# Row b_t as second load, key rows copied part by part, and the leaky step in two operations

## The chip, the cores and the metric

The kernel runs on all 8 cores of one Trainium2 chip. Every core takes four of the 32 graphs and all the weights; the cores don't exchange anything. The metric is the time on the device, in microseconds, of the slowest core.

## The reference

Each graph has 256 nodes with 128 features and a sparse weighted adjacency. It goes through four layers, each with a layer norm and a ReLU before it and a residual around it. Cut to what matters:

```python
h = relu(layernorm(x))                       # layer 0: gated graph layer
f_hom = norm * (adj @ (norm * (h @ theta)))  # norm = (row sums + 1e-6) ** -0.5
gate = sigmoid(h @ W_t + b_t)
x = x + elu(gate * f_hom + (1 - gate) * (h @ W_h))
x = x + softplus(xn @ W_self + (I - A_norm) @ xn @ W_neigh)      # layer 1
x = x + silu(rmsnorm((epsilon*h + adj @ h) @ W1 + b1)) @ W2 + b2  # layer 2
feat = h @ fc_w + fc_b                       # layer 3: 8 heads of 128 features
logits = q + k.T + (1 - adj) * -1e9          # q, k: one number per node and head
attn = softmax(leaky_relu(logits, 0.01))
x = x + sigmoid((attn @ feat) @ fp_w + fp_b + h)
```

## The kernel before, in words

The program is written engine by engine: SyncE, GpSimd, ScalarE, VectorE and TensorE each have a list of steps in a fixed order, and semaphores tie them together. The four graphs are at different layers at the same time, so that the lists interleave their steps. Nothing is planned while it runs: a step that has to wait holds everything behind it on its engine.

A step has the graph `p` as its first argument. For layer 0, the adjacency of a graph and its normed rows are transposed on TensorE (`adj_transpose`, `transpose0`) and evacuated by ScalarE (`adj_evac`, `relu_ht0`). `project(p, r)` multiplies them with the three weights theta, W_h and W_t side by side (`w_proj`) and adds b_t by a product of a matrix of ones with `bt_pad`, which is zero but for row 0. It waits for `i_proj`, the semaphore of four loads. Then comes `hop0(p)`, the product with the adjacency. ScalarE issues the loads of these weights itself: theta, (table load), W_h, W_t, W_self, and b_t only behind the first layer norm's `log_var(0, 0)` and `rstd(0, 0)`. GpSimd zeroes `bt_pad` and the matrix `ident` at its start, and counts `p_const`. The x and adjacency loads of all graphs, and the other weights, are issued by SyncE. TensorE has small products without a use in its list, `keep_warm`.

The last layer works in units of two heads, so a graph has four units, and the whole core 16. The attention logits are a product of small width: a column holds the query part and ones, a row the key part and ones. To keep precision in bf16 each number is split in three parts: `logits_high` (ScalarE), `logits_rest`, `logits_mid` and `logits_low` (VectorE) write them to `qk_cols[p]`. From there SyncE copies the three parts of the keys with `keys(p)` into `key_rows[p % 2]`, three small DMAs from SBUF to SBUF. `scores(p, u, i)` on TensorE waits for all three when it comes to a graph's first unit. A unit then goes on:

- `row_minimum` (VectorE): scores plus mask, written to `S`, with the row's minimum; one for each half `i` of the rows
- `leaky` (VectorE): the small `nm` from the minima, and then one operation over the whole unit, 128x1024, of both heads
- `exp` (ScalarE), four for a unit, `k` from 0 to 3; `k // 2` is the head. The one with `k == 0` waited for `leaky_ready`
- `reciprocal` (VectorE), `normalise` (GpSimd, or VectorE for the last two units), `turn_weights` (TensorE transposes), `et_evac` (ScalarE, some on VectorE), `attend` (TensorE, into `ps_o`)

`head_features` and `g_evac` make the features of all heads. At the end of a graph, `final_in`, `final_sigmoid` and `final_out` follow, and SyncE's `store`.

Of the kernel before, what the change touches and what calls it, by code (L numbers as in the profile page):

```python
# [14 lines left out]
def four_layer_gnn_kernel(nc, x, adj, theta, w_h, w_t, b_t, gamma, beta, w_self, w_neigh, epsilon,  # L15
# [4 lines left out]
    ALU = mybir.AluOpType  # L20
# [14 lines left out]
    SLOPE = 0.01  # L35
# [14 lines left out]
    C_ADJ, C_0, C_1, C_ZH, C_Z, C_3, C_QK = range(1, 8)  # L50
# [5 lines left out]
    with ctx:  # L56
# [23 lines left out]
        bt_pad = sb("bt_pad", [P, D])  # L80
# [82 lines left out]
        S = [sb(f"S{i}", [P, 2, HALVES, N]) for i in range(RING)]  # L163
# [98 lines left out]
        @block.sync  # L262
        def _(sp):
            def load(dst, src, semaphore):
                sp.dma_start(dst, src).then_inc(semaphore, LOADED)  # L265

            def row(vector):
                return vector.rearrange("(a n) -> a n", a=1)

            def load_graph(p):  # L270
                load(x_in[p][:, :, :], x_v[p], x_loaded[p])
                load(A[p][:, :, :], adj_v[p], adj_in[p])

            load_graph(0)
            load_graph(1)
            load_graph(2)
            load_graph(3)
            for k, vector in enumerate((gamma, beta)):
                load(short_rows[k:k + 1, :], row(vector), i_short)
            for k, vector in enumerate((q_w, k_w)):  # L280
                load(short_rows[2 + k:3 + k, :], vector.rearrange("d a -> a d"), i_short)
            load(short_rows[4:4 + HB, :], b1.rearrange("(b p) -> b p", p=P), i_short)
            load(short_rows[4 + HB:4 + 2 * HB, :], rms_w.rearrange("(b p) -> b p", p=P), i_short)
            load(short_rows[4 + 2 * HB:4 + 2 * HB + HEADS, :], fc_b.rearrange("(h e) -> h e", e=P), i_short)
            load(w_l1[:, D:2 * D], w_neigh, i_l1)
            load(w1_sb[:, :], w1, i_w1)
            load(rmsw_rows[:, :], row(rms_w).to_broadcast([P, HID]), i_w1)
            load(fc_sb, fc_w, i_heads)
            load(fp_sb[:, :, 0:D], fp_w.rearrange("(h e) d -> e h d", e=P), i_heads)
            load(fpb_rows[:, :], row(fp_b).to_broadcast([P, D]), i_heads)  # L290
            load(w2_sb[:, :, :], w2.rearrange("(b p) d -> p b d", p=P), i_mlp)
            load(b2_rows[:, :], row(b2).to_broadcast([P, D]), i_mlp)
            load(eps_col[:, :], epsilon.to_broadcast([P, 1]), i_scalars)
            load(qkb_sb[:, 0:1], row(q_b), i_scalars)
            load(qkb_sb[:, 1:2], row(k_b), i_scalars)

            def mark_rows(i):

                sp.wait_ge(p_pick, 1)
                sp.wait_ge(p_rows, i + 1)  # L300
                for h in range(HEADS):
                    load(key_rows[i][h:h + 2 * GROUP + 1:GROUP, h, :], ones_bf[:, :], keys_ready[i])

            def keys(p):

                sp.wait_ge(p_rows, p % 2 + 1)
                sp.wait_ge(qk_split[p], 3)
                if p >= 2:

                    sp.wait_ge(scored, 2 * UNITS * (p - 1))  # L310
                for part in range(3):
                    load(key_rows[p % 2][ROWS + part:ROWS + part + 1, :, :],
                         qk_cols[p][GROUP * part + HEADS:GROUP * part + 2 * HEADS, :], keys_ready[p])

            def store(p):
                sp.wait_ge(result_ready, p + 1)
                load(out_v[p], x_in[p][:, :, :], stored)

            for i in range(2):
                mark_rows(i)  # L320
            for p in range(GRAPHS):
                keys(p)
            for p in range(GRAPHS):
                store(p)
            sp.wait_ge(stored, LOADED * GRAPHS)

        @block.gpsimd
        def _(pool):
            def prep_const():
                pool.memset(bt_pad[:, :], 0.0)  # L330
                pool.memset(ident[:, :], 0.0).then_inc(p_const, 1)
                pool.memset(ones[:, :], 1.0)
                pool.memset(ones_bf[:, :], 1.0).then_inc(p_pick, 1)
                pool.wait_ge(p_const, 1)
                pool.affine_select(out=ident[:, :], in_=ident[:, :], compare_op=ALU.not_equal, fill=1.0,  # L335
                                   base=0, pattern=[[-1, P]], channel_multiplier=1).then_inc(p_const, 1)

# [165 lines left out]
        def _(act):  # L503
# [9 lines left out]
            def load_b_t():  # L513
                act.wait_ge(p_const, 1)
                act.dma_start(bt_pad[0:1, :], b_t.rearrange("(a n) -> a n", a=1)).then_inc(i_proj, LOADED)

            def load_w_self():
                act.dma_start(w_self_sb[:, :], w_self).then_inc(i_l1, LOADED)

            def table_log_exp():  # L520
                act.preload_act_table_set("natural_log_exp_and_others")  # L521
# [20 lines left out]
            def log_var(p, norm):  # L542

                moments, guard = ((2, ln_guard), (8, ln_guard_sq), (10, ln_guard), (12, ln_guard))[norm]
                act.wait_ge(moments_ready[p], moments)
                act.activation(lv[p][:, :], mv[p][:, :, 1], ACT.Ln, bias=guard[:, 0:1]).then_inc(rstd_ready[p], 1)
# [125 lines left out]
            def exp(p, u, k):  # L672

                n = UNITS * p + u
                if k == 0:
                    act.wait_ge(leaky_ready, n + 1)
                scores_ = S[n % RING][:, k // 2, k % 2, :]
                ins = act.activation(scores_, scores_, ACT.Exp, bias=nm[n % RING][:, k:k + 1], scale=-1.0,  # L678
                                     accum_out=sm[n % RING][:, k:k + 1])
                if k == 3:  # L680
                    ins.then_inc(exp_ready, 1)
# [12 lines left out]
                act.activation(ZH[p][:, :, :], ZH[p][:, :, :], ACT.Sigmoid).then_inc(sigmoid_ready, 1)  # L694

            load_theta()
            table_log_exp()
            load_w_h()
            load_w_t()
            load_w_self()  # L700
            log_var(0, 0)
            rstd(0, 0)
            load_b_t()
            adj_evac(0)
            relu_ht0(0)
            degree_logs(0)
# [258 lines left out]
        def _(dve):  # L965
# [319 lines left out]
            def leaky(p, u):  # L1285

                n = UNITS * p + u
                b = n % RING
                dve.wait_ge(minimum_ready, 2 * n + 2)
                dve.scalar_tensor_tensor(out=nm[b][:, :], in0=mx[b][:, :], scalar=SLOPE, in1=mx[b][:, :],  # L1290
                                         op0=ALU.mult, op1=ALU.min)
                flat = S[b][:, :, :, :].rearrange("p j i n -> p (j i n)")
                dve.scalar_tensor_tensor(out=flat, in0=flat, scalar=SLOPE, in1=flat, op0=ALU.mult, op1=ALU.min)\  # L1293
                    .then_inc(leaky_ready, 1)

            def reciprocal(p, u):
                n = UNITS * p + u
# [275 lines left out]
        def _(pe):  # L1573
# [239 lines left out]
                last.then_inc(attended, 1)  # L1813


            pe.wait_ge(p_const, 2)
            keep_warm(1)
            keep_warm(1)
            keep_warm(1)
# [250 lines left out]
```

## Time and profile before

| | us |
|---|---|
| median of 3 runs | 141.55 |
| lowest and highest run | 141.18, 142.17 |
| the profiled execution | 141.37 |
| its span on the slowest core (core 3) | 139.5 |
| spans of the eight cores | 135.3 to 139.5 |
| busy: TensorE, VectorE, ScalarE, GpSimd | 127.4, 114.2, 112.8, 81.6 |

The span goes from a core's first to its last instruction; what lies around it belongs to the time too. The rows that are shown further down are from the slowest core where they don't say otherwise. In a row of the timeline the first number is the start in us from the start of the span, the second how long it took; then come engine, line, operation, output and inputs with their shapes, and how many. What stands in brackets is how long the engine had been idle before, and what ended that. PE is TensorE, DVE VectorE, ACT ScalarE, POOL GpSimd and SP SyncE; an engine with a q is its queue of issued DMAs.

### The profile page before, as it was taken

How to read it: one execution, taken by the hardware profiler on the slowest of the kernel's cores; microseconds unless marked ns; L12 is line 12 of the kernel's file. 1: busy time of each engine (PE TensorE's matmuls, PEld its weight loads, DVE VectorE, ACT ScalarE, POOL GpSimd, SP SyncE). 2: the span in 40 equal slices, each digit the busy share in tenths (PEclk: the TensorE clock that was granted, in tenths of full speed). 3: DMA queues.
4: the chain of work that ended last, by engine and by line, in shares of the span. 5: the costliest groups of instructions: out<-in, count | busy, mean ns of one | idle time of the engine just before them, and what ended most of it. 6: DMA issues, size and time to landing. Idle time of an engine off the chain costs nothing.

```text
span 139.5 us, 3056 instructions; the slowest of 8 cores (135.3 to 139.5 us)
## 1 busy us (share of the span) xinstructions
PE 127.4 (91%) x895; PEld 112.6 (81%) x895; DVE 114.2 (82%) x496; ACT 112.8 (81%) x342; POOL 81.6 (58%) x125
## 2 busy tenths in 40 slices
PE   4759999999899999699899799998999999999990
PEld 4747778888799979588688798896889998999980
DVE  0472499999998799889999988998889988849842
ACT  3153799977779997698998989999998998998931
POOL 8920455065558227970294479799998988982000
PEclk9999999999999999999999999999999999999999
DMA  3898760000000000000000000000000000000013
GB/s 76 236 261 107 264 171 5 2 6 0 0 5 0 2 0 0 6 5 2 0 2 0 8 0 0 0 0 8 0 0 4 5 5 0 0 0 5 0 48 102
DMA packets 6765, 4.66 MB, mean 33 GB/s; under 512 B 697, under 2 KB 6366, under 8 KB 6750
## 3 DMA queue, kind: packets, MB, share of 16 engines
q1 hardware_dynamic: 6172, 4.22, 11.7%
q10 hardware_dynamic: 578, 0.26, 0.8%
q8 instruction: 7, 0.11, 0.3%
q14 instruction: 8, 0.07, 0.2%
HBM read 3.88 MB, written 0.52 MB: 32 GB/s over the span
## 4 chain that ended last, share of the span: by engine, by line
PE 54%; DVE 22%; DMA 10%; ACT 5%; issue 4%; SPq 3%; DVEq 0%
PE ps_o L1810 19%; PE ps_s L1575 10%; PE ps_x L1575 10%; PE ps_t L1794 5%; DMA bt_pad<-L_gnn_b_t_dram 4%; DMA key_rows<-qk_cols 4%; PE ps_x L1794 3%; PE ps_t L1575 3%; SPq L265 3%; DVE st L1065 2%; DMA x_in<-x_dram 2%; DVE S L1280 2%; DVE S L1293 2%; PE ps_o L1575 1%; DVE xn L1078 1%
## 5 line engine op out<-in xcount | busy, mean ns | idle before, releaser
L428 POOL TENSOR_SCALAR S<-S,rc 128x256 f32<-128x256 f32 x56 | 35.1, 642 | 12.4 <-DVE rc L1299 12.3
L1810 PE MATMUL ps_o<-G,ET 128*128 128x128 f32 x256 | 33.6, 276 | 0.0
L678 ACT ACTIVATE S<-S,nm 128x256 f32<-128x256 f32 x64 | 32.0, 504 | 1.5 <-DVE S L1293 1.5
L1810 PEld LDWEIGHTS ps_o<-G,ET 128*128 128x128 f32 x256 | 31.7, 192 | 0.9 <-issue 0.3
L1280 DVE CUSTOM_DVE_ANT_0 S<-ps_s,A 128x256 f32<-128x256 f32 x64 | 24.1, 418 | 2.4 <-issue 2.2
L1293 DVE SCALAR_TENSOR_TENSOR S<-S 128x1024 f32<-128x1024 f32 x16 | 19.4, 1212 | 0.0
L1575 PE MATMUL ps_s<-key_rows,qk_cols 128*128 128x512 bf16 x32 | 12.1, 384 | 2.6 <-DMA key_rows<-qk_cols 2.6
L1575 PE MATMUL ps_o<-ident 128*128 128x128 f32 x62 | 11.8, 324 | 1.8 <-POOL ident L335 1.8
L689 ACT ACTIVATE ET<-ps_t 128x512 f32<-128x512 f32 x20 | 11.8, 592 | 2.0 <-PE ps_t L1794 1.3
L678 ACT ACTIVATION_READ_ACCUMULATOR S<-S,nm 128x1 f32 x64 | 12.4, 194 | 0.0
L1575 PEld LDWEIGHTS ps_o<-ident 128*128 128x128 f32 x62 | 10.7, 236 | 2.1 <-POOL ident L335 1.8
L1794 PE MATMUL ps_t<-ident,S 128*128 128x128 f32 x80 | 12.0, 273 | 0.0
L1794 PEld LDWEIGHTS ps_t<-ident,S 128*128 128x128 f32 x80 | 9.6, 141 | 0.5
L388 POOL TENSOR_SCALAR xn<-x_in,mv,rs 128x128 f32<-128x128 f32 x4 | 3.5, 882 | 9.9 <-ACT rs L550 9.9
L1575 PEld LDWEIGHTS ps_s<-key_rows,qk_cols 128*128 128x128 bf16 x32 | 3.0, 97 | 5.9 <-DMA key_rows<-qk_cols 3.2
L1794 PE MATMUL ps_x<-ident,S 128*128 128x128 f32 x48 | 7.2, 273 | 0.0
L644 ACT ACTIVATE G<-ps_x 128x512 f32<-128x512 f32 x12 | 7.0, 586 | 0.0
L1575 PE MATMUL ps_x<-y,AT 128*128 128x128 f32 x48 | 6.7, 282 | 0.1
L521 ACT ACT_TABLE_LOAD x4 | 5.1, 1283 | 1.3 <-PEq L2059 1.2
L1575 PEld LDWEIGHTS ps_x<-y,AT 128*128 128x128 f32 x48 | 5.8, 191 | 0.3 <-ACT y L665 0.2
L1794 PEld LDWEIGHTS ps_x<-ident,S 128*128 128x128 f32 x48 | 5.8, 141 | 0.3
L1575 PE MATMUL ps_x<-w_high,zt_high 128*128 128x512 f32 x12 | 6.0, 502 | 0.0
(253 smaller groups left out, 350.4 us busy)
## 6 DMA issues: line engine op xcount, KB each, us to landing
A<-adj_dram SPq DMA_DIRECT2D x4, 256.0 KB, 6.7
x_in<-x_dram SPq DMA_DIRECT2D x4, 128.0 KB, 6.2
w_sb<-L_gnn_W_dram SPq DMA_DIRECT2D x2, 256.0 KB, 6.0
G<-L_gnn_fc_w_dram SPq DMA_DIRECT2D x1, 512.0 KB, 8.5
G<-L_gnn_fp_w_dram SPq DMA_DIRECT2D x1, 512.0 KB, 9.1
out_dram<-x_in SPq DMA_DIRECT2D x4, 128.0 KB, 1.9
rmsw_rows<-L_gnn_rms_weight_dram SPq DMA_DIRECT2D x1, 256.0 KB, 8.1
key_rows<-ones_bf SPq DMA_DIRECT2D x16, 1.5 KB
```

The source lines that it names most:

```text
L265: sp.dma_start(dst, src).then_inc(semaphore, LOADED)
L388: last = pool.tensor_scalar(xn[p][:, r, :], src[:, r, :], mv[p][:, r, 0:1], rs[p][:, r:r + 1], ALU.subtract, ALU.mult)
L428: last = pool.tensor_scalar(weights, weights, rc[n % RING][:, k:k + 1], 1.0, ALU.mult, ALU.mult)
L521: act.preload_act_table_set("natural_log_exp_and_others")
L644: act.activation(G[p][:, k // 2, 4 * (k % 2):4 * (k % 2) + 4, :].rearrange("p h d -> p (h d)"), feature_banks[p][k % 2][:, :], ACT.Copy).t ...
L678: ins = act.activation(scores_, scores_, ACT.Exp, bias=nm[n % RING][:, k:k + 1], scale=-1.0, accum_out=sm[n % RING][:, k:k + 1])
L689: act.activation(ET[j][:, :, :].rearrange("p a n -> p (a n)"), turn_banks[p][j][:, :], ACT.Copy)\
L1280: last = dve.tensor_tensor_reduce(S[n % RING][:, j, i, :], ps_s[i][:, j * N:(j + 1) * N], A[p][:, i, :], 1.0, 3e38, ALU.add, ALU.min, mx[n ...
L1293: dve.scalar_tensor_tensor(out=flat, in0=flat, scalar=SLOPE, in1=flat, op0=ALU.mult, op1=ALU.min)\
L1575: return pe.matmul(dst, left, right, start=start, stop=stop)
L1794: last = pe.transpose(turn_banks[p][j][:, m * N + i * P:m * N + (i + 1) * P], S[n % RING][:, j, i, m * P:(m + 1) * P], ident[:, :])
L1810: last = pe.matmul(ps_o[:, i * D:(i + 1) * D], ET[j][:, m, i * P:(i + 1) * P], G[p][:, m, h, :], start=(h == 0 and i == 0 and m == 0), sto ...
```

## The change

On ScalarE, b_t is the second load that is issued, behind theta's; the table load comes behind all five loads. As `bt_pad` must be zero before, its memset counts `p_const` too, and the waits on this semaphore go up by one on GpSimd and TensorE. On SyncE, `keys(p)` copies the first part as soon as `logits_high` is done, and waits before each of the others for the step that writes it. On VectorE, the leaky step of a unit is two operations of 128x512, one for each head, each with its own count, and each exponential waits for that of its head.

```diff
             def keys(p):
                 sp.wait_ge(p_rows, p % 2 + 1)
-                sp.wait_ge(qk_split[p], 3)
+                sp.wait_ge(columns_ready[p], C_QK)
                 if p >= 2:
                     sp.wait_ge(scored, 2 * UNITS * (p - 1))
                 for part in range(3):
+                    if part > 0:
+                        sp.wait_ge(qk_split[p], part + 1)
                     load(key_rows[p % 2][ROWS + part:ROWS + part + 1, :, :],
...
             def prep_const():
-                pool.memset(bt_pad[:, :], 0.0)
+                pool.memset(bt_pad[:, :], 0.0).then_inc(p_const, 1)
                 pool.memset(ident[:, :], 0.0).then_inc(p_const, 1)
...
-                pool.wait_ge(p_const, 1)
+                pool.wait_ge(p_const, 2)
...
             def exp(p, u, k):
                 n = UNITS * p + u
-                if k == 0:
-                    act.wait_ge(leaky_ready, n + 1)
+                act.wait_ge(leaky_ready, 2 * n + k // 2 + 1)
...
             load_theta()
-            table_log_exp()
+            load_b_t()
             load_w_h()
             load_w_t()
             load_w_self()
+            table_log_exp()
             log_var(0, 0)
             rstd(0, 0)
-            load_b_t()
             adj_evac(0)
...
-                flat = S[b][:, :, :, :].rearrange("p j i n -> p (j i n)")
-                dve.scalar_tensor_tensor(out=flat, in0=flat, scalar=SLOPE, in1=flat, op0=ALU.mult, op1=ALU.min)\
-                    .then_inc(leaky_ready, 1)
+                for j in range(2):
+                    flat = S[b][:, j, :, :].rearrange("p i n -> p (i n)")
+                    dve.scalar_tensor_tensor(out=flat, in0=flat, scalar=SLOPE, in1=flat, op0=ALU.mult, op1=ALU.min)\
+                        .then_inc(leaky_ready, 1)
...
-            pe.wait_ge(p_const, 2)
+            pe.wait_ge(p_const, 3)
```

## Rows read from the trace of the kernel before

**Rows 1.** The cores side by side: span and granted clock of TensorE.

```profile
core 3: 139.5 us, clock 1.000
core 4: 135.3 us, clock 0.996
```

**Rows 2.** Timeline of TensorE, the product of hop0(0), on core 3, then core 4.

```profile
15.80 1.16 PE L1575 MATMUL ps_s<-y,AT 128*128 128x128 f32 x8
...
11.55 1.16 PE L1575 MATMUL ps_s<-y,AT 128*128 128x128 f32 x8
```

**Rows 3.** Timeline of core 3, all engines, 0 to 20 us: the start.

```profile
1.21 1.28 ACT L521 ACT_TABLE_LOAD   x1 [1.21 <-PEq L2059]
...
2.24 0.48 ACTq L518 DMA_DIRECT2D w_self_sb<-L_gnn_W_self_dram  x1
...
4.46 0.30 ACT L546 ACTIVATE lv<-mv,ln_guard 128x2 f32<-128x2 f32 x1 [1.96 <-DVE mv L1072]
...
4.79 0.45 ACTq L515 DMA_DIRECT2D bt_pad<-L_gnn_b_t_dram  x1
...
8.63 0.39 ACT L554 ACTIVATE ht<-ps_s 128x256 f32<-128x256 f32 x1
...
10.27 1.65 PE L1575 MATMUL ps_s<-w_proj,ht 128*128 128x384 f32 x2 [1.54 <-DMA bt_pad<-L_gnn_b_t_dram]
```

**Rows 4.** Busy time by stretch: PE, PEld, DVE, ACT, POOL; clock, DMA share, GB/s.

```profile
60.00:79.00 19.00, 17.55 (x117) 14.77 (x117) 18.74 (x73) 17.58 (x42) 9.44 (x15) 1.00 0.01 2
79.00:97.00 18.00, 17.43 (x136) 15.59 (x135) 16.18 (x72) 17.47 (x58) 14.66 (x21) 1.00 0.01 3
97.00:112.00 15.00, 15.00 (x117) 13.43 (x116) 13.90 (x56) 13.96 (x46) 13.99 (x19) 1.00 0.01 2
```

**Rows 5.** Timeline of core 3, 50 to 66 us: the keys of graph 0.

```profile
54.10 0.45 ACT L639 ACTIVATE qk_cols<-ps_s,qk_bias 16x256 bf16<-16x256 f32 x1
...
55.41 0.42 DVE L1265 TENSOR_TENSOR qk_cols<-qk_rest,qk_cols 16x256 bf16<-16x256 f32 x1
...
55.90 2.05 SPq L265 DMA_DIRECT2D key_rows<-qk_cols  x3
...
59.16 0.60 PE L1575 MATMUL ps_s<-key_rows,qk_cols 128*128 128x512 bf16 x2 [1.15 <-DMA key_rows<-qk_cols]
...
59.69 0.06 DVE L971 MEMSET fence<- 128x1 f32 x1 [0.93 <-PE ps_s L1575]
```

**Rows 6.** Timeline of core 3: first scores of graphs 1 and 2 on TensorE.

```profile
78.65 0.39 PE L1575 MATMUL ps_s<-key_rows,qk_cols 128*128 128x512 bf16 x1 [0.85 <-DMA key_rows<-qk_cols]
...
96.61 0.39 PE L1575 MATMUL ps_s<-key_rows,qk_cols 128*128 128x512 bf16 x1 [0.57 <-DMA key_rows<-qk_cols]
```

**Rows 7.** Waits of TensorE: us in total, times, longest.

```profile
PE ps_s L1575 <- DMA key_rows<-qk_cols: 2.6, 3, 1.1
```

**Rows 8.** Instructions of w_self_sb: from the issue of its load to the landing.

```profile
DMA to landing us min/median/max: 6.2/6.2/6.2
```

**Rows 9.** Timeline of TensorE on core 0: first projection, and hop0(0).

```profile
9.78 0.91 PE L1575 MATMUL ps_s<-w_proj,ht 128*128 128x384 f32 x2 [1.35 <-DMA bt_pad<-L_gnn_b_t_dram]
...
13.13 1.16 PE L1575 MATMUL ps_s<-y,AT 128*128 128x128 f32 x8
```

**Rows 10.** The chain that ended last, core 3, 54 to 82 us: start, share.

```profile
57.31 1.80 DMA key_rows<-qk_cols
...
62.05 1.13 DVE S L1293
```

**Rows 11.** VectorE's groups by shape: busy us, mean ns of one, idle before.

```profile
L1039 DVE TENSOR_TENSOR w_low<-w_sb,w_high 128x512 fp32r<-128x512 f32 x1 | 0.7, 681 | 0.0
```

**Rows 12.** By line, duration in ns, min/median/max: normalise, nm, leaky.

```profile
L428 POOL TENSOR_SCALAR S<-S,rc x56: 468/478/1520, 68.8 to 125.8; 128x256 f32<-128x256 f32 x56
...
L1290 DVE SCALAR_TENSOR_TENSOR nm<-mx x16: 118/249/517, 61.5 to 126.5; 128x4 f32<-128x4 f32 x16
...
L1293 DVE SCALAR_TENSOR_TENSOR S<-S x16: 1206/1212/1221, 62.0 to 126.6; 128x1024 f32<-128x1024 f32 x16
```

## The prediction

> **What bounds the kernel now.** I read four views in this order. First the cores side by side: core 3 is the slowest with a span of 139.5 us, core 4 the fastest with 135.3 [rows 1]. Then the same product on both, the first one of hop0(0): it starts at 15.80 on core 3 and at 11.55 on core 4 [rows 2]. The span less that start is 123.7 us on core 3 and 123.75 on core 4. So everything behind hop0(0) takes the same time on both, however early it starts; the whole 4.2 us between these cores arises in the first 16 us, and no load binds later work even when that work runs 4 us ahead. A gain in the start is passed on to the end one for one.
>
> Third, the start of core 3 [rows 3]. The first projection waits for the semaphore of the four loads of the projection (theta, b_t, W_h, W_t). Row b_t is issued last, at 4.79, behind the first layer norm on ScalarE's queue, and TensorE starts at 10.27 after 1.54 us of idling that the profile puts down to that load. What the projection needs besides, the transposed activations, is ready at 8.63 + 0.39 = 9.02.
>
> Last, the attention part. Between 60 and 79 us VectorE is busy 18.74 of 19 us; from 79 to 97 TensorE has 17.43 of 18 and ScalarE 17.47; from 97 to 112 TensorE is busy all the time [rows 4]. So VectorE sets the pace until about 79, TensorE behind it. TensorE stands still at three places for the key rows of a new graph: graph 0 at 59.16 (1.15 us), graph 1 at 78.65 (0.85), graph 2 at 96.61 (0.57) [rows 5, 6]. These three are all; for graph 3 it doesn't wait [rows 7].
>
> **Part 1, b_t as second load.** It moves one DMA issue from 4.79 to the second slot and pushes W_h, W_t and w_self back by one slot each; the table load (1.28 us), now between the first two issues, goes behind all five. An issue takes 0.48 us, a slot some 0.5; now theta's ends before 1.21 and w_self, the fourth, starts at 2.24 [rows 3]. So the five start at about 0.73, 1.25, 1.74, 2.24 and 2.75, and the table is loaded from 3.25 to 4.53. The first activation behind it ran at 4.46 [rows 3]: at most 0.1 us late, and hidden, since the normed rows that follow from it are transposed behind the adjacency in TensorE's queue, and ScalarE, which evacuates the adjacency first, comes to them only at 8.63. The wait for the zeroed pad costs nothing either: it is GpSimd's first instruction. W_t takes the slot at 2.24 in which w_self is issued now, and w_self landed 6.2 us after it [rows 3, 8], at 8.44, with one more load of 64 KB ahead of it. So all four loads are there by 8.44, or by 8.95 if they land one slot later. Both are before 9.02. TensorE then starts at about 9.07: 1.20 us gained on core 3.
>
> What that becomes at hop0(0) depends on TensorE's clock. On core 3 the first two wide products take 1.65 us, on core 0 0.91 [rows 3, 9]: core 3 is at the lower level (1.2 GHz), core 0 at the higher (2.4 GHz). From the first projection to hop0(0) core 3 needs 15.80 - 10.27 = 5.53 us and core 0 13.13 - 9.78 = 3.35. If the slowest core goes through the same pattern 1.2 us earlier, the gain is 1.20; that is my value. If the clock rises at the same instant as now, the last 1.2 us of old higher-level work is done at half speed and the gain is 0.6. If it is up from the start, the gain is 1.20 + 2.18 = 3.4. These are the bounds.
>
> **Part 2, key rows part by part.** Nothing is added but waits on SyncE's queue; the three copies and their order stay. For graph 0, logits_high ends at 54.55, logits_low at 55.83, and now all three issues follow it: 55.90, then 0.67 us apart [rows 5]. The last one lands 1.80 us after the start of its issue at 57.31 [rows 10]. After the change part 0 goes out at about 54.6; part 1 once logits_mid is done, which is before logits_low starts at 55.41; part 2 at 55.41 + 0.67 = 56.1. It lands at 57.9 instead of 59.11: 1.2 us earlier. TensorE then finds it landed when it gets there, at 58.0 (59.16 less 1.15). VectorE, which sets the pace, waited 0.93 us for these scores [rows 5], so it can gain no more than that. ScalarE's own queue follows close behind; I take 0.8 of 0.93.
>
> For graph 1 the parts lie further apart, so part 2 alone is left behind logits_low: the copy lands about 1.3 us earlier and the whole 0.85 us of TensorE's wait goes. For graph 2 the same 1.3 us: 0.57 us of wait now, plus the 0.85 that TensorE has gained before. Together at most 1.3 us for both. Behind these waits TensorE is the bound, but it is fed by ScalarE, which has only 0.53 us of idling between 79 and 97 [rows 4]. I take 1.0; the bounds are 0.4 and 1.4. While SyncE waits for a middle part, only the next copies and the stores at the end are queued behind it, and nobody waits for those then. Graph 3 gains nothing. The first half of the scores' operands is not read early, since TensorE still waits for all three.
>
> **Part 3, leaky in two operations.** It removes 16 operations of 128x1024 at 1212 ns [rows 12] and adds 32 of 128x512. The trace has a two-input operation of 128x512 from SBUF at 681 ns [rows 11]. A following operation starts before the last has ended: of 1.21 us the chain counts 1.13 [rows 10]. So a pair costs 681 + 681 - 80 = 1282, 0.07 us more than now (0.15 without that overlap). The first head's exponentials may start 0.53 us earlier, the second's 0.07 later. On the pace-setting stretch of VectorE lie three units of graph 0: 0.2 us lost. The other 13, 0.9 us, fall where VectorE has 1.82 us (79 to 97) and 1.1 us (97 to 112) to spare [rows 4], and are hidden; without that cover they cost 0.9. Since ScalarE hardly ever waits for the leaky step on the chain, I count no gain for the earlier start.
>
> One thing could make this part dearer. GpSimd's normalising operation takes 478 ns as a rule and up to 1520, about one leaky operation more; VectorE's tiny operation ahead of the leaky one takes between 118 and 517 ns; the leaky operation itself is always 1206 to 1221 [rows 12]. The two engines exclude each other here, and the leaky operation, right behind another VectorE operation, never lost its turn. I take it that the second half follows its first half just as closely: no extra cost. The Trainium skill (SBUF — State Buffer, section "SBUF: two separate sides") says that a VectorE operation with two inputs from SBUF and a GpSimd operation that reads SBUF share one port pair, which the first holds for its whole instruction while the other blocks. By that rule a GpSimd operation may get in between the halves, and 16 second halves would wait for one each; its consequence is priced below as a rival.
>
> **The sum.** 1.2 (start) + 0.8 (graph 0) + 1.0 (graphs 1 and 2) - 0.2 (leaky) = 2.8 us. The profiled execution took 141.37 us, 139.5 of span and 1.9 around it; 136.7 + 1.9 = 138.6. The median of the runs is 0.18 above that execution: 138.7 or 138.8. I say 138.7.
>
> **Rivals.**
> 1. The keys gain little, since ScalarE can't feed a TensorE that is ahead: 1.2 + 0.8 + 0.4 - 0.2 = 2.2, and if the clock rises at the old instant too, 1.6: 139.4 to 140.0. For it speaks ScalarE's 97% from 79 to 97 [rows 4]. Chance 0.2.
> 2. The clock rises sooner, as TensorE's longest pause before the projection is gone. For it: core 0 with a pause of 1.35 us [rows 9] is at the higher level already. Against: the slowest of eight cores counts. 1 to 2 us more: 136.7 to 137.7. Chance 0.12.
> 3. The load that is really late is W_t, not b_t, so that the first part does nothing: 141.55 - 1.6 = 139.95. Against it: w_self, behind W_t, had landed at 8.44 [rows 8]. Chance 0.06.
> 4. Slower: a GpSimd operation gets in between the halves. Each unit then costs 0.07 + 0.47 = 0.54 us on VectorE, 8.6 us in 16 units; with 2.9 us of slack [rows 4] 5.7 are left, against 3.0 gained: 144.2. It decides from 3.0 + 2.9 = 5.9 us in 16 units on, 0.37 per unit. Against it: the leaky operation's steady 1206 to 1221 ns [rows 12]. Chance 0.05.
>
> **How the numbers follow.** The forecast has 0.54, other outcomes near no change 0.03. The likeliest case reaches from 137.9 to 139.4; with half of rivals 1 and 3 and most of rival 2 the range is 137.0 to 140.4, and some 2 in 10 lie outside. Over 1%, which is about what a measurement of this kernel can tell from no change, means under 140.13: the forecast, rivals 1 and 2 and half of 3 give 0.83 of it, which I round to 0.8 for unknown causes; 0.15 within 1%; 0.05 slower.
>
> **What would show it.** Right, if on the slowest core the first projection starts near 9.1, the span less hop0(0)'s start falls from 123.7 to about 122.1, scores of graph 0 don't wait for key rows any more, and the 32 leaky operations take some 680 ns each with the second starting 0.6 behind the first. Wrong, if the projection still waits for a load, if TensorE's waits for keys return as waits for ScalarE's evacuations, or if second halves start over 1 us behind the first ones.

## The result, and the profile after

The median of four runs is 137.68 us (136.94 to 138.44), against 141.56 for four runs of the kernel before: a ratio of 0.9717, with a 95% interval of 0.9657 to 0.9777. The comparisons leave disturbed executions out, so a ratio needn't be that of two medians. The profiled execution took 137.9 us, 135.8 of it span on the slowest core, now core 7. The forecast was 138.7 with a range of 137.0 to 140.4: the time lies inside, 1.0 us below the forecast. Its terms are another matter.

The page of the changed kernel: span and busy times, the row of the leaky operations, and the chain's shares by engine.

```profile
span 135.8 us, 3072 instructions; the slowest of 8 cores (133.9 to 135.8 us)
...
PE 126.8 (93%) x895; PEld 111.4 (82%) x895; DVE 117.0 (86%) x512; ACT 112.4 (83%) x342; POOL 80.9 (60%) x125
...
PE 54%; DVE 30%; ACT 6%; issue 5%; DMA 2%; DVEq 0%
...
L1295 DVE SCALAR_TENSOR_TENSOR S<-S 128x512 f32<-128x512 f32 x32 | 22.5, 742 | 0.0
```

VectorE is busy 117.0 us against 114.2 before, and 1.1 of these 2.8 us were expected (16 times 0.07): the leaky operations take 22.5 us in all, where 16 of 1212 ns made 19.4. The spread between cores has shrunk from 4.2 to 1.9 us.

**One split for all that follows.** The prediction divided a span into the start of the first product of hop0(0) and the rest behind it. The rest was 123.7 us on every core, so it measures everything behind the start free of the noise of the loads. Core 3 before, core 7 after: span 139.5 to 135.8 is 3.7; the start of hop0(0) went from 15.80 [rows 2] to 13.32, which is 2.48 (1.20 forecast); the rest went from 123.70 to 122.48, which is 1.22 (1.6 forecast).

The start, timeline of core 7 (answers to [rows 3]); the last line is core 2, TensorE alone.

```profile
1.21 0.62 ACTq L517 DMA_DIRECT2D bt_pad<-L_gnn_b_t_dram  x1
...
2.24 0.48 ACTq L513 DMA_DIRECT2D w_proj<-L_gnn_W_t_dram  x1
...
3.23 1.28 ACT L523 ACT_TABLE_LOAD   x1 [3.23 <-issue]
...
4.76 0.30 ACT L548 ACTIVATE lv<-mv,ln_guard 128x2 f32<-128x2 f32 x1 [0.24 <-DVE mv L1073]
...
5.33 2.29 DVE L1079 TENSOR_SCALAR xn<-x_in,mv,rs 128x128 f32<-128x128 f32 x2 [0.60 <-ACT rs L552]
...
5.73 1.81 POOL L352 MEMSET key_rows<- 128x2048 bf16 x1
...
8.40 0.39 ACT L556 ACTIVATE ht<-ps_s 128x256 f32<-128x256 f32 x1 [0.61 <-PE ps_s L1581]
...
8.93 1.62 PE L1577 MATMUL ps_s<-w_proj,ht 128*128 128x384 f32 x2
...
11.38 0.81 PE L1577 MATMUL ps_s<-w_proj,ht 128*128 128x384 f32 x2
...
13.32 1.16 PE L1577 MATMUL ps_s<-y,AT 128*128 128x128 f32 x8
...
8.50 0.91 PE L1577 MATMUL ps_s<-w_proj,ht 128*128 128x384 f32 x2 [1.59 <-DMA w_proj<-L_gnn_W_t_dram]
```

The issues and the table load stand where they were forecast to within 0.04 us, and so nearly does the first projection, at 8.93 (forecast 9.07). No load holds it there. `ht`, the transposed activations, comes at 8.40 + 0.39, and late because the two operations of `xn` take 2.29 us together: GpSimd's memset of `key_rows` runs between them. In the trace of before this happened too, on cores 0, 1 and 7, where b_t hid it; on core 3 the pair took 0.60. On core 2 the wait for b_t has turned into one of 1.59 us for W_t. Last, core 7's second pair of wide products takes 0.81 us, where core 3's before took 1.49: the clock had risen by then. (The level is read from such durations. The granted clock of core 3 is 1.000 for the whole span [rows 1], although its wide products take 1.65 and 1.49 us.) From first projection to hop0(0) it takes 13.32 - 8.93 = 4.39 us instead of 5.53.

The keys of graph 0 (answers to [rows 5]), and the waits of TensorE for key rows (answer to [rows 7]).

```profile
51.62 0.45 ACT L641 ACTIVATE qk_cols<-ps_s,qk_bias 16x256 bf16<-16x256 f32 x1
...
52.15 2.10 SPq L265 DMA_DIRECT2D key_rows<-qk_cols  x3
...
52.93 0.42 DVE L1266 TENSOR_TENSOR qk_cols<-qk_rest,qk_cols 16x256 bf16<-16x256 f32 x1
...
55.78 0.60 PE L1577 MATMUL ps_s<-key_rows,qk_cols 128*128 128x512 bf16 x2 [0.24 <-DMA key_rows<-qk_cols]
...
56.31 0.06 DVE L972 MEMSET fence<- 128x1 f32 x1
```

```profile
PE ps_s L1577 <- DMA key_rows<-qk_cols: 0.2, 1, 0.2
```

The first part now goes out 0.1 us behind `logits_high`, before `logits_low` has begun. Of 2.6 us of waiting for keys 0.2 is left, and VectorE's `fence` doesn't wait for scores. The first score of graph 0 comes 42.46 us after hop0(0)'s start (55.78 - 13.32), before it was 43.36.

Busy time by stretch, for the stretches of [rows 4] placed at the same work.

```profile
56.00:76.00 20.00, 19.17 (x127) 15.90 (x126) 19.72 (x79) 18.90 (x43) 10.98 (x18) 1.00 0.01 3
76.00:94.00 18.00, 17.98 (x137) 15.57 (x136) 16.94 (x76) 17.90 (x60) 15.15 (x21) 1.00 0.01 2
94.00:109.00 15.00, 14.74 (x114) 13.03 (x113) 14.76 (x64) 14.73 (x48) 14.20 (x21) 1.00 0.01 2
```

For the leaky step the last of these lines matters: from 94 to 109 VectorE idles 0.24 us of 15, where it had 1.1 to spare before, and TensorE, which never stood still there, now does for 0.26.

The leaky pairs and GpSimd beside them, VectorE and GpSimd of core 7, at four places.

```profile
58.23 1.91 DVE L1295 SCALAR_TENSOR_TENSOR S<-S 128x512 f32<-128x512 f32 x2
...
58.98 0.62 POOL L384 TENSOR_SCALAR A<-A 128x512 f32<-128x512 f32 x1
...
62.72 1.29 DVE L1295 SCALAR_TENSOR_TENSOR S<-S 128x512 f32<-128x512 f32 x2
...
95.96 1.82 DVE L1295 SCALAR_TENSOR_TENSOR S<-S 128x512 f32<-128x512 f32 x2
95.99 1.23 POOL L421 TENSOR_TENSOR ZH<-ZH,bfin_rows 128x256 f32<-128x256 f32 x1
...
116.55 1.81 DVE L1295 SCALAR_TENSOR_TENSOR S<-S 128x512 f32<-128x512 f32 x2
116.58 1.23 POOL L421 TENSOR_TENSOR ZH<-ZH,bfin_rows 128x256 f32<-128x256 f32 x1
```

Of the 16 pairs 12 take 1.27 to 1.29 us, the forecast 1.28 to the hundredth. The other four take 1.91, 1.58, 1.82 and 1.81. At 95.96 GpSimd's `features_bias` (L421) is ready 0.03 us after the first half has begun. It ends at 97.22, and VectorE's second half ends only at 97.78: GpSimd's operation ran between the halves. At 58.23 it is another operation of GpSimd, the one at 58.98, that starts when the first half has ended.

### The profile page after: what moved, and what is told of

Read it like the earlier page. It is cut to its first block, busy times and chain, and to the rows that moved or that the text cites. A ratio compares the mean times of both kernels' runs of the same rounds, so it can differ in the third digit from the quotient of the medians.

```text
span 135.8 us, 3072 instructions; the slowest of 8 cores (133.9 to 135.8 us)
## 1 busy us (share of the span) xinstructions
PE 126.8 (93%) x895; PEld 111.4 (82%) x895; DVE 117.0 (86%) x512; ACT 112.4 (83%) x342; POOL 80.9 (60%) x125
## 4 chain that ended last, share of the span: by engine, by line
PE 54%; DVE 30%; ACT 6%; issue 5%; DMA 2%; DVEq 0%
PE ps_o L1812 17%; PE ps_x L1577 14%; PE ps_s L1577 9%; DVE S L1295 6%; PE ps_t L1796 5%; DVE S L1281 3%; DVE xn L1079 3%; PE ps_t L1577 3%; PE ps_x L1796 3%; DVE st L1066 2%; DMA x_in<-x_dram 2%; PE ps_o L1577 1%; DVE G L1229 1%; PE ps_x L1581 1%; DVE mix L1120 1%
## 5 line engine op out<-in xcount | busy, mean ns | idle before, releaser
L430 POOL TENSOR_SCALAR S<-S,rc 128x256 f32<-128x256 f32 x56 | 35.5, 650 | 11.5 <-DVE rc L1301 11.2
L1295 DVE SCALAR_TENSOR_TENSOR S<-S 128x512 f32<-128x512 f32 x32 | 22.5, 742 | 0.0
L679 ACT ACTIVATION_READ_ACCUMULATOR S<-S,nm 128x1 f32 x64 | 12.3, 193 | 0.0
L1577 PEld LDWEIGHTS ps_x<-w_sb,G 128*128 128x128 f32 x48 | 5.6, 191 | 1.1 <-issue 1.1
L1577 PE MATMUL ps_x<-w_sb,G 128*128 128x128 f32 x48 | 6.1, 280 | 0.2 <-ACT G L631 0.2
```

The source lines that it names most:

```text
L430: last = pool.tensor_scalar(weights, weights, rc[n % RING][:, k:k + 1], 1.0, ALU.mult, ALU.mult)
L1577: return pe.matmul(dst, left, right, start=start, stop=stop)
```

## The experiments

In the tables "rest" is the span less hop0(0)'s start, the median of the eight cores with its lowest and highest; "high" is on how many cores the first two wide products run at the higher level (0.84 to 0.91 us; 1.62 to 1.65 is the lower, and what lies between began at one and ended at the other). "Projection" and "hop0(0)" are starts on the slowest core.

### The three parts, each alone, and two together

`e1_bt`, b_t alone, against before:

```diff
-                pool.memset(bt_pad[:, :], 0.0)
+                pool.memset(bt_pad[:, :], 0.0).then_inc(p_const, 1)
...
             load_theta()
-            table_log_exp()
+            load_b_t()
...
             load_w_self()
+            table_log_exp()
...
-            load_b_t()
...
```

> Row b_t as second load alone. The rest, which is the span less the start of hop0(0)'s product, stays at the 123.7 us of the kernel before on every core, since this part touches nothing behind it. The slowest core's hop0(0) starts at 12.3 to 13.5 instead of 15.8, so the time is 138.7 to 139.3 (ratio 0.98 to 0.985). The rival that this part is worth only the 1.2 us by which the projection starts earlier, and that the higher clock in the changed kernel's start was chance: 140.3, ratio 0.991.

`e2_keys`, the keys alone, against before:

```diff
-                sp.wait_ge(qk_split[p], 3)
+                sp.wait_ge(columns_ready[p], C_QK)
...
                 for part in range(3):
+                    if part > 0:
+                        sp.wait_ge(qk_split[p], part + 1)
```

> Key rows part by part alone. The start stays as before. Forecast: the rest falls from 123.7 by the 1.8 us of the prediction to 121.9, time 139.8 (ratio 0.987). The rival that it is fed by ScalarE and can't use all of TensorE's lead: the rest is 122.5 or more, as in the whole change.

`e3_leaky`, the two halves alone, against before:

```diff
-                if k == 0:
-                    act.wait_ge(leaky_ready, n + 1)
+                act.wait_ge(leaky_ready, 2 * n + k // 2 + 1)
...
-                flat = S[b][:, :, :, :].rearrange("p j i n -> p (j i n)")
+                for j in range(2):
+                    flat = S[b][:, j, :, :].rearrange("p i n -> p (i n)")
...
```

> The leaky step in two operations alone. My theory: it costs, 0.2 to 0.8 us in the rest (123.9 to 124.5), since a pair takes 0.07 us longer and now and then a GpSimd operation gets in between the halves (1.91 instead of 1.28 us for a pair, in the changed kernel). The rival, that the earlier start of the first head's exponentials feeds ScalarE and helps: the rest is under 123.5. The prediction's own figure was 0.2, so 123.9.

`e4_bt_keys`, the change with the leaky step in one operation again (the edit of `e3_leaky` taken out of the changed kernel):

```diff
-                act.wait_ge(leaky_ready, 2 * n + k // 2 + 1)
+                if k == 0:
+                    act.wait_ge(leaky_ready, n + 1)
...
```

> The whole change without the split of the leaky step. My theory: the rest is 121.9 to 122.2, against 122.5 to 122.75 with the split, and the time 137.2 (ratio to before 0.969). The rival, that the split pays once TensorE runs ahead: the rest is 122.6 or more and the time 137.8 or more.

| kernel | median us | ratio, 95% | projection | hop0(0) | rest | high |
|---|---|---|---|---|---|---|
| before | 142.04 | 1 | 10.27 | 15.80 | 123.7 (123.67 to 123.80) | 3 |
| `e1_bt` | 138.64 | 0.9762 (0.9716 to 0.9809) | 8.88 | 13.82 | 123.7 (123.67 to 123.84) | 7 |
| `e2_keys` | 139.86 | 0.9843 (0.9794 to 0.9891) | 10.12 | 16.13 | 121.7 (121.60 to 121.87) | 4 |
| `e3_leaky` | 142.34 | 1.0017 (0.9976 to 1.0057) | 10.21 | 16.23 | 124.1 (124.01 to 124.41) | 3 |
| `e4_bt_keys` | 137.64 | 0.9700 (0.9654 to 0.9747) | 8.99 | 14.02 | 121.7 (121.66 to 122.07) | 7 |
| after | 137.68 | 0.9717 (0.9657 to 0.9777) | 8.93 | 13.32 | 122.5 (122.45 to 122.75) | 7 |

(The median for before is that of the job of these four; its other columns are from the profile shown above. The row for after is that of the result, from another job.) The first projections of the slowest cores:

```profile
8.88 1.65 PE L1575 MATMUL ps_s<-w_proj,ht 128*128 128x384 f32 x2 [2.23 <-DMA w_proj<-L_gnn_W_t_dram]
...
13.82 1.16 PE L1575 MATMUL ps_s<-y,AT 128*128 128x128 f32 x8
```

```profile
10.12 1.65 PE L1577 MATMUL ps_s<-w_proj,ht 128*128 128x384 f32 x2 [1.72 <-DMA bt_pad<-L_gnn_b_t_dram]
...
16.13 1.05 PE L1577 MATMUL ps_s<-y,AT 128*128 128x128 f32 x7
```

The first two lines are `e1_bt` on core 1, the others `e2_keys` on core 0. In the rest the parts separate cleanly. b_t leaves the rest as it is to 0.04 us and moves only the start: 0.0238 of 142.04 is 3.4 us. The keys leave the start's pattern as it is (high on 4 cores, before on 3) and take 2.0 us off the rest, 1.8 forecast. The split adds: 0.4 us to the rest when it is alone, 0.8 when the keys are there too (122.5 against 121.7). In the time of the slowest core neither is large enough to be told from the spread of the runs; in the rest of eight cores both are, since the ranges don't meet.

In the time of the slowest core the parts don't add up so neatly: alone, b_t brings 3.4 us and the keys 2.2, together 5.6; `e4_bt_keys` with both brings 4.3. The intervals, some 0.7 us to each side, nearly cover this, and the start of the slowest core differs from run to run. `e1_bt` missed one of its expectations: hop0(0) of its slowest core came at 13.82, not at 12.3 to 13.5. The time of `e4_bt_keys`, 137.64, lies between the two that were expected, 137.2 and 137.8; there the rest decides, and it was shorter than expected.

With the leaky step whole, the same place looks as follows in `e4_bt_keys` (core 5, VectorE and GpSimd):

```profile
96.45 1.21 DVE L1295 SCALAR_TENSOR_TENSOR S<-S 128x1024 f32<-128x1024 f32 x1
96.49 1.77 POOL L421 TENSOR_TENSOR ZH<-ZH,bfin_rows 128x256 f32<-128x256 f32 x1
...
97.81 0.42 DVE L1282 CUSTOM_DVE_ANT_0 S<-ps_s,A 128x256 f32<-128x256 f32 x1
```

GpSimd's operation is ready 0.04 us late again, but there is no gap for it: it lasts 1.77 us on record, where it takes 0.73 when nothing is in its way (at 87.68 in this run), and it ends 0.6 us behind the whole leaky operation. In the trace of before it took 1.77 us at this place as well (at 99.54). Split, it ends 0.6 us behind the first half (1.23 us on record), and the second half is the one that waits. That agrees with the rule of the Trainium skill that the prediction quoted (SBUF — State Buffer, "SBUF: two separate sides"): the holder keeps the ports to the end of its instruction, and the end of the first half is such an end.

### What the split costs, and what the earlier exponentials bring

`e5_split_wait_both`: each exponential waits for both halves, so that the split has its cost and not its use.

```diff
-                act.wait_ge(leaky_ready, 2 * n + k // 2 + 1)
+                act.wait_ge(leaky_ready, 2 * n + 2)
```

> The whole change, but every exponential waits for both halves of its unit, so that nothing starts earlier by the split and only its cost is left. If the earlier start of the first head is worth nothing, as I think by now, the rest (span less the start of hop0(0)) is 122.5 to 122.8, as with the whole change. If it gives back part of what the split costs, the rest is 123.0 or more.

`e6_split_late`: graphs 0 and 1 with the whole operation, graphs 2 and 3 split.

```diff
-                act.wait_ge(leaky_ready, 2 * n + k // 2 + 1)
+                act.wait_ge(leaky_ready, n + 1 if p < 2 else 2 * (n - UNITS) + k // 2 + 1)
...
-                for j in range(2):
+                parts = 2 if p >= 2 else 1
+                for j in range(parts):
...
```

> Rows b_t and keys as in the change, the leaky step split for the units of graphs 2 and 3 only. The rest is 121.7 without the split and 122.5 with it in all units. If most of the loss arises in the stretch in which VectorE is nearly full behind the second half (94 to 109 us in the changed kernel), the rest is 122.1 to 122.5. If it arises while graph 0 is on, 121.7 to 121.9.

`e10_split_in_four`: four operations of 128x256 for a unit, each exponential behind its own. Three seams for one.

```diff
-                act.wait_ge(leaky_ready, 2 * n + k // 2 + 1)
+                act.wait_ge(leaky_ready, 4 * n + k + 1)
...
-                    flat = S[b][:, j, :, :].rearrange("p i n -> p (i n)")
+                    for i in range(2):
+                        part = S[b][:, j, i, :]
...
```

> Rows b_t and keys as in the change, and the leaky step in four operations of 128x256, one for each exponential. This takes the suspected cost three times. If the split costs by its seams (0.8 us in the rest for 16 of them): 48 seams give 1.8 to 3 us, a rest of 123.5 to 124.7. The rival, that finer steps feed ScalarE earlier and so pay back: a rest of 122.5 or less.

| kernel | one run, us | rest | leaky, us busy |
|---|---|---|---|
| `e4_bt_keys`, no seam | (137.54) | 121.7 (121.66 to 122.07) | 19.4 |
| `e6_split_late`, 8 seams | 136.9 | 122.4 (122.20 to 123.65) | |
| after, 16 seams | (137.9) | 122.5 (122.45 to 122.75) | 22.5 |
| `e5_split_wait_both`, 16 seams | 137.49 | 122.6 (122.48 to 123.3) | 22.5 |
| `e10_split_in_four`, 48 seams | 140.75 | 125.1 (124.86 to 125.29) | 26.1 |

```profile
L1296 DVE SCALAR_TENSOR_TENSOR S<-S 128x256 f32<-128x256 f32 x64 | 26.1, 465 | 0.0
```

`e5_split_wait_both` tells that the earlier start of the first head's exponentials is worth at most 0.1 us: with it and without it the rest is the same within the spread. `e6_split_late` tells where the cost arises: the split of graphs 2 and 3 alone brings 0.7 of the 0.8 us. In graphs 0 and 1 a split costs next to nothing at the end, though one pair in graph 0 is 0.6 us longer. `e10_split_in_four` shows the price with more of the suspected cause: the units take 26.1 us of VectorE instead of 19.4, and the rest grows by 3.3 over `e4_bt_keys`, more than the 1.8 to 3 that were expected. Of its 16 units 7 take 1.41 or 1.42 us, the price of three plain seams; the others take 1.62 to 2.16.

The long pairs are not chance. In the eight cores of the changed kernel, of its second run and of `e5_split_wait_both`, the pair that begins 82.6 to 83.5 us after hop0(0) and the one at 103.2 to 104.1 take 1.82 (1.81 in some) every time. In `e3_leaky` these two pairs are as long. They belong to the first unit of graph 2 and the third of graph 3, and are those in which `features_bias` stands ready. The pair 67 us behind hop0(0), in graph 1, is long (1.58) on some cores only, and the rest is not shorter on the cores without it.

How the 0.8 us divide can be read from the start of `nm`, the small operation ahead of a unit's leaky step, counted from hop0(0) and taken as the median of the eight cores. The table shows how much later it comes with the split than without it.

| us later, at the start of | first unit of graph 2 | its second unit | its last unit | last unit of graph 3 |
|---|---|---|---|---|
| after, against `e4_bt_keys` | 0.17 | 0.64 | 0.77 | 0.78 |
| `e6_split_late`, against `e4_bt_keys` | 0.04 | 0.52 | 0.65 | 0.68 |
| `e3_leaky`, against before | 0.20 | 0.22 | 0.35 | 0.38 |

So the first pair of graph 2, with `features_bias` between its halves, brings 0.47 of the 0.8 us. The graphs ahead of it bring 0.17 and the two plain pairs behind it 0.07 each; graph 3 adds nothing, though it has the other long pair. In `e3_leaky` the same long pair of graph 2 costs 0.02. There VectorE had idled behind this unit's leaky operation, and the longer pair only fills that time. On core 3 of the kernel before:

```profile
99.51 1.21 DVE L1293 SCALAR_TENSOR_TENSOR S<-S 128x1024 f32<-128x1024 f32 x1
...
101.57 0.42 DVE L1280 CUSTOM_DVE_ANT_0 S<-ps_s,A 128x256 f32<-128x256 f32 x1 [0.85 <-issue]
```

With the keys part by part these 0.85 us are gone: in `e4_bt_keys` the row minimum at 97.81 starts 0.15 us behind the leaky operation's end. That accounts for the difference between the 0.4 us of the split alone and its 0.8 us with the keys. A kernel with GpSimd's `features_bias` moved out of the way would test it directly; that wasn't tried.

### The start: the clock, and the loads

`e7_before_warm`: the kernel before, with `keep_warm(4)` in place of `keep_warm(1)` ahead of the first projection: more of the small products without a use, so that TensorE pauses less there. b_t is still the last load.

```diff
             transpose0(0)
-            keep_warm(1)
+            keep_warm(4)
             project(0, 0)
```

> The kernel before with four small products instead of one ahead of the first projection, so that TensorE works through the wait for row b_t; b_t is still loaded last. If the higher clock is a gain of its own, that comes with the shorter pause: most cores have the higher level (0.91 us for the first two wide products) at the first projection, the slowest core's hop0(0) starts at 13.3 to 14.5 and the time is 139.5 to 140.5. If the pause has nothing to do with it: 141 to 142, with as many cores at the lower level as before.

`e8_bt_keys_warm`: `e4_bt_keys` with `keep_warm(3)` there, and `e12_warm_again` the same once more.

```diff
             transpose0(0)
-            keep_warm(1)
+            keep_warm(3)
             project(0, 0)
```

> Row b_t and keys as in the change, leaky in one operation, and three small products instead of one ahead of the first projection. The rest stays at 121.7. If pauses of TensorE there keep the clock down on the slowest core, its hop0(0) starts at 12.5 to 13.3 and the time is 136.0 to 136.8. If not, 137.3 to 137.9, or a little slower by the added products.

`e9_wt_third`: `e8_bt_keys_warm` with W_t one slot earlier, where b_t took its place.

```diff
             load_theta()
-            load_b_t()
             load_w_h()
             load_w_t()
+            load_b_t()
             load_w_self()
```

> As e8_bt_keys_warm, but W_h and W_t are loaded second and third and b_t fourth, so that the load now found to end the wait, W_t, is issued one slot (0.5 us) earlier. If its slot counts, the first projection of the cores that wait for it starts 0.3 to 0.5 us earlier, their hop0(0) too, and the time is 0.2 to 0.5 us under that of e8 in this job. If what W_t waits for is the traffic of the x and adjacency loads: the same time as e8.

`e11_change_again` is the changed kernel in the same job as `e9_wt_third` and `e12_warm_again`, so that these three share their runs of the kernel before.

> The whole change once more, for a comparison with e8 and e9 on the same chip: 137.5 to 138.2.

> e8_bt_keys_warm once more on the same chip as the change. By the rests (121.7 against 122.5) and the start it should be 0.6 to 1.2 us faster than the change in this job; if the slowest core's start decides alone, less than 0.3.

| kernel | ratio, 95% | projection | hop0(0) | rest | high |
|---|---|---|---|---|---|
| `e7_before_warm` | 0.9858 (0.9802 to 0.9914) | 10.30 | 13.65 | 123.7 (123.56 to 123.85) | 8 |
| `e8_bt_keys_warm` | 0.9645 (0.9605 to 0.9684) | 8.85 | 13.26 | 121.8 (121.69 to 121.90) | 8 |
| `e12_warm_again` | 0.9667 (0.9619 to 0.9714) | 8.77 | 12.15 | 121.9 (121.69 to 122.45) | 8 |
| `e11_change_again` | 0.9690 (0.9647 to 0.9734) | 7.86 | 12.28 | 122.6 (122.36 to 122.82) | 8 |
| `e9_wt_third` | 0.9612 (0.9572 to 0.9652) | 8.24 | 11.71 | 121.8 (121.68 to 122.49) | 8 |

TensorE on the slowest cores of `e7_before_warm`, then `e8_bt_keys_warm`, then `e9_wt_third`:

```profile
10.30 0.91 PE L1575 MATMUL ps_s<-w_proj,ht 128*128 128x384 f32 x2 [2.64 <-DMA bt_pad<-L_gnn_b_t_dram]
...
13.65 1.16 PE L1575 MATMUL ps_s<-y,AT 128*128 128x128 f32 x8
```

```profile
8.85 0.91 PE L1577 MATMUL ps_s<-w_proj,ht 128*128 128x384 f32 x2 [1.85 <-DMA w_proj<-L_gnn_W_t_dram]
...
13.26 1.16 PE L1577 MATMUL ps_s<-y,AT 128*128 128x128 f32 x8
```

```profile
8.24 0.84 PE L1577 MATMUL ps_s<-w_proj,ht 128*128 128x384 f32 x2
...
11.71 1.16 PE L1577 MATMUL ps_s<-y,AT 128*128 128x128 f32 x8
```

`e7_before_warm` changes the clock alone. On its slowest core the first projection is as late as before (10.30, before 10.27), and 2.64 us of it are still a wait for b_t. But the products run at the higher level on all eight cores, hop0(0) follows 3.35 us behind instead of 5.53, which is what core 0 needed before [rows 9], and the kernel is 1.4% faster, 2.0 us (a ratio that rests on three runs).

Moving b_t goes with nearly the same effect on the clock. With b_t last and one small product the first wide products are at the higher level on 10 of 24 cores (before, `e2_keys`, `e3_leaky`); with b_t second and one small product on 51 of 56 (`e1_bt`, `e4_bt_keys`, `e5_split_wait_both`, `e6_split_late`, `e10_split_in_four`, and the change twice). How an earlier b_t raises the clock is not shown. The length of the wait ahead of the projection doesn't decide it alone: core 5 of the kernel before idled 3.57 us there and was at the higher level. Cores 6 and 7 of the changed kernel have the same rows on TensorE up to 7.67, and then the two transposes of `xn` take 0.44 us on core 6 and 0.69 on core 7.

After b_t has moved, filler has little left to give: 0.9645 and 0.9667 against 0.9700 for `e4_bt_keys`, intervals that overlap. `e8_bt_keys_warm` came at 137.16, where 136.0 to 136.8 was expected if the clock had held it back. `e12_warm_again` was expected to be 0.6 to 1.2 us faster than the change in the same job, and its median is lower by only 0.13 us, although its rest is shorter by 0.7. So the split's cost, clear in the rest, is not shown in the time of the slowest core: the starts differ more than that. What is then late is W_t, up to 1.85 us on the slowest core of `e8_bt_keys_warm`. `e9_wt_third` gives W_t its old slot back and puts b_t behind it. Then no core waits for a weight; three don't idle at all there and the others 0.34 to 0.41 us for `ht`. Its runs have a median of 135.97 us (135.84 to 137.08), against 137.20 for the change and 137.07 for `e12_warm_again` in the same job. That is 1.1 us under `e12_warm_again`, where 0.2 to 0.5 were expected of one slot; what makes up the remainder isn't shown. It is the fastest of all, 0.9612, though the intervals of it and of the change still touch (0.9652 and 0.9647); it also has the leaky step whole.

Even so, two other loads come next. On core 0 of the changed kernel the first projection is at 7.70, but hop0(0) only at 12.41: in between TensorE waits for the adjacency of the next graph.

```profile
7.70 0.91 PE L1577 MATMUL ps_s<-w_proj,ht 128*128 128x384 f32 x2 [1.03 <-DMA w_proj<-L_gnn_W_t_dram]
...
9.97 0.66 PE L1644 MATMUL ps_x<-ident,A 128*128 128x128 f32 x4 [1.14 <-DMA A<-adj_dram]
...
12.41 0.82 PE L1577 MATMUL ps_s<-y,AT 128*128 128x128 f32 x5
```

The other is behind hop0(0), here on core 3 of `e6_split_late`, the core with the rest of 123.65 that stands out in its row above:

```profile
11.45 1.16 PE L1578 MATMUL ps_s<-y,AT 128*128 128x128 f32 x8
...
21.87 0.42 PEld L1612 LDWEIGHTS ps_t<-ident,G 128*128 128x128 f32 x4 [0.99 <-DMA fpb_rows<-L_gnn_fp_b_dram]
```

## Why the prediction was right, and where it was not

The direction came as argued, and so did two of the mechanisms: b_t's wait went off the start, and the keys' waits off the attention part. The split gives nothing back, as was counted, but costs more. The time fell 3.9 us where 2.8 was forecast. In the spans it is 3.7, made of errors of both signs: 1.28 more at the start, mostly by the clock, 0.2 more for the keys, 0.6 less by the leaky step. That they partly cancel is luck, and the forecast is closer to the time for it.

**Start: 1.20 forecast, 2.48 on the slowest cores profiled.** The first projection moved by 1.34 (10.27 to 8.93), close to the 1.20 of the working, though what ends the wait there, `xn` cut apart by GpSimd's memset, was not foreseen. The failed step is "if the slowest core goes through the same pattern 1.2 us earlier, the gain is 1.20; that is my value". It didn't go through the same pattern: from projection to hop0(0) it took 4.39 us instead of 5.53. That is what rival 2, given 0.12, forecast, to about half of the 2.18; its reason, that TensorE's longest pause is gone, is not shown. `e7_before_warm` shows that this lever exists by itself and is worth 2.0 us, and the start's 2.48 lies inside the bounds of 0.6 to 3.4. Over the runs of `e1_bt` the part is even worth 3.4 us (2.7 to 4.0 by its interval), the upper bound, at which the clock is up from the start. The argument against it, "the slowest of eight cores counts", was the weak one: the cores not at the higher level fell from five to one or none, so the slowest gained with the others.

**"All four loads are there by 8.44, or by 8.95": wrong on some cores.** It was worked out from one landing on core 3. W_t was waited for up to 1.59 us after the change, 2.23 in `e1_bt`. So rival 3 was partly true with b_t moved: W_t became the late load on some cores, though not so as to undo the gain. With W_t in its old slot no core waited for it (`e9_wt_third`).

**"No load binds later work even when that work runs 4 us ahead": too wide.** It held down to the hop0(0) at 11.55 of core 4 before. Some cores of later kernels, with hop0(0) between 11.2 and 12.2, wait 0.4 to 1.0 us for `fpb_rows` or some 0.3 for `rmsw_rows`, and in the start the next adjacency binds.

**Keys: 1.8 forecast, 2.0 measured** (rest of `e2_keys` and `e4_bt_keys`, 121.7 against 123.7). For graph 0, 0.8 was taken of 0.93, and 0.90 came; that leaves 1.1 for graphs 1 and 2, where 1.0 was taken. Rival 1, that ScalarE can't feed a TensorE that is ahead, is out: in `e4_bt_keys` TensorE is busy 15.00 of the 15 us from 94.7 on.

```profile
94.70:109.70 15.00, 15.00 (x120) 13.63 (x119) 14.63 (x64) 14.66 (x48) 14.77 (x21) 1.00 0.01 3
```

**Leaky: 0.2 forecast, 0.8 measured.** Two steps failed. "The second half follows its first half just as closely: no extra cost" holds for 12 pairs of 16; the other four cost 2.0 us more on VectorE (0.63 + 0.30 + 0.54 + 0.53). The evidence for it was that a leaky operation right behind `nm` was never longer than 1221 ns. That was the wrong row to go by. The trace of before had a pair of equal operations cut apart by GpSimd, `xn` on core 1:

```profile
5.38 2.23 DVE L1078 TENSOR_SCALAR xn<-x_in,mv,rs 128x128 f32<-128x128 f32 x2 [0.60 <-ACT rs L550]
```

It takes 2.23 us where it takes 0.60 undisturbed (core 3 before). The second step is the cover: the 13 later units were "hidden" in a slack of VectorE read from the trace before, 1.82 and 1.1 us [rows 4]. Of the second, 0.85 us was the idling behind the first leaky operation of graph 2, and the keys' part of the change took it away; the stretch of `e4_bt_keys` above has 15 - 14.63 = 0.37 left. A slack that consists of waits is spent when the same change takes these waits away. So 0.6 of the 0.8 us arose in graph 2, where the prediction had counted nothing, and 0.47 of them at one long pair. The prediction's uncovered price, 0.9 for 13 units at 0.07, comes near the 0.8 by chance: of these 13 units only two plain pairs cost their 0.07 each at the end. Rival 4, GpSimd between the halves, had the mechanism and not the number: 4 pairs instead of 16, 3.1 us on VectorE in all (22.5 - 19.4) instead of 8.6, and so under its own point of decision of 5.9.

## What to carry to other kernels

Compare the cores of one run before pricing an early wait: a fixed point such as hop0(0) splits the span into a start that differs between cores and a rest that doesn't, and edits of a few tenths of a microsecond can be read in the rest when the runs' times can't tell them. Slack read from the trace before is only slack if the same change doesn't take away the waits that it consists of. Cutting a long VectorE operation in two makes a gap in which GpSimd can take its turn, so look for the GpSimd operation that stands waiting during it; and when a load is moved ahead of others, ask on every core which of these is late next.

## What the runs showed of the hardware that was not expected

- The first two wide products of the kernel before ran at TensorE's higher level (2.4 GHz, 0.91 us) on three of eight cores, and wholly or in part at the lower (1.2 GHz, up to 1.65 us) on the other five. A few more small products in the pause ahead of the projection brought all eight to the higher level, worth 2.0 us, although that pause then still held a wait of 2.64 us for a load.
- A GpSimd operation that becomes ready 0.03 us after a VectorE operation of 128x512 with two SBUF inputs has begun waits for its end, and then runs ahead of the next VectorE operation, although that one stood in the queue all along: 1.82 us for the pair instead of 1.28. It did so at the same two places on all 24 cores looked at. A memset of 1.81 us on GpSimd did the same between two operations of 128x128 at the start, when they began 5.32 us or more after the span's start, and not when they began by 5.30, on all cores of all runs here: the pair took 1.66 to 2.29 us instead of 0.60 to 0.80.
- What such an inserted operation costs in the end depends on what follows: 0.47 us where the next VectorE step was ready at once, 0.02 where VectorE had idled 0.85 us behind that place.
- A seam between two such VectorE operations costs 0.07 us by itself, for 128x512 (1.28 against 1.21) and for 128x256 (three seams, 1.42).
